# Causal attention of degree 4: part of the denominators summed by accumulating DMA, small transfers issued by SyncE

### What does this kernel compute?

```python
def polynomial_attention(q, k, v, degree, is_causal):   # degree = 4, N = 4096, H = 16, D = 32
    a = jnp.einsum('bhnd,bhmd->bhnm', q, k) ** degree
    if is_causal:
        a = jnp.tril(a)
    denom = jnp.sum(a, axis=-1, keepdims=True)
    return jnp.einsum('bhnm,bhmd->bhnd', a / denom, v)
```

### What does the change do?

The off-diagonal steps of the chunks 2 to 7 whose key block i has i % 3 == 1 (36 of the 144 steps of a group) get no denominator matmuls. Instead GpSimd issues a DMA of the step's powers (128 x 2048 fp32, 1 MB) into a tile power_sum in SBUF: the first of a chunk writes it, the others add to it, each after the one before has landed. At the last step of the chunk TensorE runs one denominator pass over power_sum. A power buffer that such a step filled is free once its numerators are done and its DMA has landed. The small transfers of the chunk ends and the weight loads, which GpSimd issued, are issued by SyncE, sorted by time with the loads of queries, keys and values.

```diff
--- before.py
+++ after.py
@@ -557,6 +557,7 @@
         den_packed = [sb(f"den_packed{i}", [P, PACK]) for i in range(2)]
         inv_packed = [sb(f"inv_packed{i}", [P, PACK]) for i in range(2)]
         att = [sb(f"att{i}", [P, CHUNK]) for i in range(2)]
+        power_sum = [sb(f"power_sum{i}", [P, HPG, CHUNK]) for i in range(2)]
         totals = [sb(f"totals{i}", [P, 2, CHUNK]) for i in range(2)]
         weights = keep["feed"][:, :].rearrange("p (k e) -> p k e", k=KT)
         first_att = keep["feed"][:, :].rearrange("p (g n) -> p g n", g=NG)
@@ -587,6 +588,8 @@
         inverse_loaded = [sem(f"inverse_loaded{i}") for i in range(2)]
         piece_ready = sem("piece_ready")
         totals_taken = sem("totals_taken")
+        sum_landed = [sem(f"sum_landed{i}") for i in range(2)]
+        sum_used = sem("sum_used")
         att_ready = sem("att_ready")
         att_stored = [sem(f"att_stored{i}") for i in range(2)]
         weights_loaded = sem("weights_loaded")
@@ -606,6 +609,8 @@
         on_act = sorted(by_act + diagonals)
         wider = [st for st in diagonals if st not in chunk_end]
         AP, MASKS = len(on_act), len(wider)
+        by_dma = [st for st in range(S) if st not in diagonals and steps[st][0] >= 2 and steps[st][1] % 3 == 1]
+        summed = [j for j in range(NCH) if any(steps[st][0] == j for st in by_dma)]
 
 
         def swap_after(j):
@@ -653,9 +658,18 @@
             if st in on_act:
                 wait(eng, act_powers, g * AP + up_to(on_act, st))
 
+        def wait_sum(eng, g, st):
+
+            par = steps[st][0] % 2
+            same = [m for m in by_dma if steps[m][0] % 2 == par]
+            wait(eng, sum_landed[par], (g * len(same) + up_to(same, st)) * 16)
+
         def wait_powers_free(eng, g, st):
 
-            wait(eng, step_used, g * S + (st - POWBUF // HALVES + 1))
+            before = st - POWBUF // HALVES
+            wait(eng, step_used, g * S + (before + 1))
+            if before in by_dma:
+                wait_sum(eng, g, before)
 
         def both(buf, st, count):
 
@@ -679,35 +693,90 @@
         w_out = keep["w_out"][:, :].rearrange("p (k e) -> p k e", k=KT)
         block = ctx.enter_context(nc.Block())
 
+        LAST_START = chunk_end[NCH - 2] + 1
+
         @block.sync
         def _(sp):
+            def load_queries(g, c):
+                wait(sp, q_free, g * NCH + (c + 1 - QBUF))
+                sp.sem_inc(load_open, 1)
+                for a, part in enumerate(Q_PARTS):
+                    if not (is_first(g) and c == 0):
+                        sp.dma_start(q_stack[c % QBUF][a * D:(a + 1) * D, :, :],
+                                     q_src[part, g, :, :, c * CHUNK:(c + 1) * CHUNK]).then_inc(q_loaded[c % QBUF], 16)
+
+            def load_keys(g, c):
+                wait(sp, kv_free, g * NCH + (c + 1 - NCH))
+                sp.sem_inc(load_open, 1)
+                sp.dma_start(v_grp[:, c * BPC:(c + 1) * BPC, :],
+                             v_src[g, :, c * BPC:(c + 1) * BPC, :]).then_inc(v_loaded[c], 16)
+                for a, part in enumerate(K_PARTS):
+                    if not (is_first(g) and c == 0):
+                        sp.dma_start(k_stack[c][a * D:(a + 1) * D, :, :],
+                                     k_src[part, g, :, :, c * CHUNK:(c + 1) * CHUNK]).then_inc(k_loaded[c], 16)
+
+            def pack(g, j):
+                par = j % 2
+                sp.wait_ge(totals_taken, g * NCH + (j + 1))
+                sp.sem_inc(load_open, 1)
+                for h in range(HPG):
+                    sp.dma_start(den_packed[par][h * D:(h + 1) * D, :],
+                                 totals[par][h * D:h * D + 1, 1, :].rearrange("o (a b) -> o a b", b=PACK)).then_inc(packed[par], 16)
+
+            def spread(g, j):
+                par = j % 2
+                sp.wait_ge(inverse_ready, g * NCH + (j + 1))
+                sp.sem_inc(load_open, 1)
+                sp.dma_start(inv_scr[par].rearrange("h (a b) -> (h a) b", b=PACK), inv_packed[par][:, :]).then_inc(inverse_stored[par], 16)
+                sp.wait_ge(inverse_stored[par], (g * (NCH // 2) + (j // 2 + 1)) * 16)
+                sp.sem_inc(load_open, 1)
+                for h in range(HPG):
+                    sp.dma_start(inv_den[par][h * D:(h + 1) * D, :],
+                                 inv_scr[par, h:h + 1, :].broadcast_to([D, CHUNK])).then_inc(inverse_loaded[par], 16)
+
+            def store(g, j):
+                sp.wait_ge(att_ready, g * NCH + (j + 1))
+                sp.sem_inc(load_open, 1)
+                sp.dma_start(att_dst[g, :, j * CHUNK:(j + 1) * CHUNK], att[j % 2][:, :]).then_inc(att_stored[j % 2], 16)
+
+            def load_weights(g, t):
+                wait(sp, surveyed, (g * 3 + t) * PIECES)
+                sp.sem_inc(load_open, 1)
+                sp.dma_start(weights[:, :, :], quarters[t][g]).then_inc(weights_loaded, 16)
+
+            ends = [(at - 2, pack, j) for j, at in enumerate(PACKED_AT)]
+            ends += [(at + 0.5, spread, j) for j, at in enumerate(PACKED_AT)]
+            ends += [(at + 0.5, store, j) for j, at in enumerate(NORMAL_AT)]
+            surveys = [(at - 9.5, load_weights, t) for t, at in enumerate(SURVEY_AT)]
+            after = [event for event in ends if event[0] >= LAST_START]
+            inside = [(at, stage, n, 0) for at, stage, n in ends if at < LAST_START]
+            inside += [(at, stage, n, 0) for at, stage, n in surveys]
+
+            def by_time(events):
+
+                return sorted(events, key=lambda event: event[0])
+
+            first = [(chunk_end[c - 2] + 1.5 if c > 1 else -20 + c, load_queries, c, 0) for c in range(NCH)]
+            first += [(chunk_end[c - 2] + 1.6 if c > 1 else -20 + c + 0.5, load_keys, c, 0) for c in range(NCH)]
+            later = [(chunk_end[c - 2] + 1.5 if c > 1 else (0.6 if c == 1 else LAST_START - S + 1.5), load_queries, c, 0) for c in range(NCH)]
+            later += [(LAST_START - S + BPC * c + BPC - 1 + WEIGH_LAG + 1.5, load_keys, c, 0) for c in range(NCH)]
+            later += [(at - S, stage, n, 1) for at, stage, n in after]
+
             def group(g):
-                for c in range(NCH):
...
+                for _, stage, n, back in by_time(inside + (first if is_first(g) else later)):
+                    stage(g - back, n)
 
             groups(sp, group)
-
 
             sp.wait_ge(att_stored[0], ((NG - 1) * (NCH // 2) + 1) * 16)
             sp.wait_ge(surveyed, 3 * PIECES * NG)
             sp.dma_start(first_att, att_scr.rearrange("(g p) n -> p g n", p=P)[:, :, 0:CHUNK]).then_inc(first_att_loaded, 16)
+            for _, stage, n in by_time(after):
+                if n < NCH - 1 or stage is store:
+                    stage(NG - 1, n)
             sp.wait_ge(first_att_loaded, 16)
+            for i in range(2):
+                sp.wait_ge(att_stored[i], NG * NCH // 2 * 16)
 
         @block.tensor
         def _(pe):
@@ -755,11 +824,21 @@
                 for hh in range(HPG):
                     mm = pe.matmul(sums_ps(j)[hh * D:(hh + 1) * D, 0, n0:], v_grp[:, i, hh * D:(hh + 1) * D],
                                    both(powers, st, POWBUF)[:, hh, n0:], start=(i == 0), stop=(st == chunk_end[j]))
+                if st in by_dma:
+                    mm.then_inc(step_used, 1)
 
             def denominators(g, st):
 
                 j, i = steps[st]
                 n0 = first_query(st)
+                if st in by_dma:
+                    return
+                if j in summed and st == chunk_end[j]:
+                    wait_sum(pe, g, max(m for m in by_dma if steps[m][0] == j))
+                    for hh in range(HPG):
+                        mm = pe.matmul(sums_ps(j)[hh * D:(hh + 1) * D, 1, :], ones[:, :], power_sum[j % 2][:, hh, :],
+                                       start=False, stop=False)
+                    mm.then_inc(sum_used, 1)
                 for hh in range(HPG):
                     mm = pe.matmul(sums_ps(j)[hh * D:(hh + 1) * D, 1, n0:], ones[:, :],
                                    both(powers, st, POWBUF)[:, hh, n0:], start=(i == 0), stop=(st == chunk_end[j]))
@@ -844,70 +923,28 @@
             pool.affine_select(out=triangle[:, :], in_=triangle[:, :], compare_op=ALU.is_ge, fill=0.0, base=0,
                                pattern=[[1, P]], channel_multiplier=-1).then_inc(triangle_ready, 1)
 
-            def pack(g, j):
...
-            events = []
...
+            def add_up(g, st):
+                j = steps[st][0]
+                mine = [m for m in by_dma if steps[m][0] == j]
+                wait_powers(pool, g, st)
+                if st == mine[0]:
+                    wait(pool, sum_used, g * len(summed) + (summed.index(j) - 1))
+                    pool.sem_inc(dma_open, 1)
+                    pool.dma_start(power_sum[j % 2][:, :, :], both(powers, st, POWBUF)).then_inc(sum_landed[j % 2], 16)
+                else:
+                    wait_sum(pool, g, mine[mine.index(st) - 1])
```

(17 more changed lines are left out.)

### What does the profiler show before the change?

One profiled execution on the slowest core, in us unless ns is written; L12 is line 12 of the kernel. 1 busy time (PEld: TensorE's weight loads), 2 busy tenths in 40 slices (PEclk: granted clock), 3 DMA queues, 4 the chain that ended last, 5 costly groups with the idle time before them and its releaser, 6 DMA issues. The chain is left out here.

```text
span 2998.3 us, 63589 instructions
## 1 busy us (share of the span) xinstructions
PE 2850.1 (95%) x25008; PEld 1346.6 (45%) x25008; DVE 2104.2 (70%) x2208; ACT 1736.6 (58%) x2204; POOL 467.2 (16%) x486
## 2 busy tenths in 40 slices
PE   6999889999999999999999995899999999999997
PEld 4888633334444334444444432344444444444443
DVE  4777678888988878888888884774546464555553
ACT  3767578888888888888888873522222222222221
POOL 2888821100211011100211000100000000000000
PEclk9999989999999999999999997999999999999999
DMA  4334441202321122110312003201011010101000
GB/s 156 104 110 115 115 105 49 72 16 51 81 61 48 27 65 71 48 41 27 88 54 72 23 10 106 87 22 43 1 43 43 1 43 0 43 1 43 0 15 15
DMA packets 170769, 158.36 MB, mean 53 GB/s; under 512 B 86096, under 2 KB 135744, under 8 KB 170496
## 3 DMA queue, kind: packets, MB, share of 16 engines
q1 hardware_dynamic: 152288, 112.27, 13.6%
q0 software_dynamic: 18208, 42.21, 4.4%
HBM read 111.97 MB, written 42.20 MB: 51 GB/s over the span
## 5 line engine op out<-in xcount | busy, mean ns | idle before, releaser
L825 ACT ACTIVATE squares<-pair_ps 128x1024 f32<-128x1024 f32 (+3 forms) x1152 | 1074.3, 963 | 210.3 <-PE pair_ps L736 189.3
L958 DVE TENSOR_TENSOR powers<-squares 128x2048 f32<-128x2048 f32 x404 | 914.4, 2286 | 161.0 <-ACT squares L825 158.2
L756 PE MATMUL pair_ps<-powers,v_grp 128*32 128x512 f32 (+3 forms) x4608 | 562.5, 559 | 18.6 <-ACT squares L825 16.4
L764 PE MATMUL pair_ps<-powers,ones 128*32 128x512 f32 (+3 forms) x4608 | 560.2, 557 | 0.0
L1304 ACT ACTIVATE silu<-ring,unscale 128x512 f32<-128x512 f32 x128 | 87.8, 686 | 534.8 <-PE ring L1201 534.8
L1201 PE MATMUL ring<-hT_mid,w_gate 128*128 128x512 f16 x1536 | 358.7, 384 | 21.4 <-DVE hid L1413 12.2
L1201 PE MATMUL ring<-hT_mid,w_up 128*128 128x512 f16 x1536 | 352.4, 379 | 0.0
L1215 PE MATMUL y_ps<-w_down,kept 128*128 128x512 f16 x1536 | 340.5, 382 | 10.6 <-DVE kept L1453 10.6
L1413 DVE SCALAR_TENSOR_TENSOR hid<-ring,unscale,silu 128x512 f32<-128x512 f32 x128 | 95.9, 749 | 297.2 <-ACT silu L1304 297.2
L736 PE MATMUL pair_ps<-q_stack,k_stack 128*32 128x512 f16 (+3 forms) x4096 | 295.5, 359 | 1.1 <-ACT squares L825 0.9
L736 PEld LDWEIGHTS pair_ps<-q_stack,k_stack 128*32 128x32 f16 x4096 | 120.1, 97 | 302.2 <-issue 272.6
(11 more groups left out here) (154 smaller groups left out, 3145.8 us busy)
## 6 DMA issues: line engine op xcount, KB each, us to landing
k_stack<-qk_scr SPq DMA_DIRECT2D x112, 128.0 KB, 4.7
x_in<-in_x SPq DMA_DIRECT2D x32, 256.0 KB, 3.0
v_scr<-v_out SPq DMA_DIRECT2D x32, 256.0 KB, 2.6
qk_scr<-qk_round SPq DMA_DIRECT2D x32, 256.0 KB, 2.6
qk_scr<-qk_rest SPq DMA_DIRECT2D x32, 256.0 KB, 2.8
first_q<-qk_scr SPq DMA_DIRECT2D x64, 128.0 KB, 3.4
v_grp<-v_scr SPq DMA_DIRECT2D x32, 256.0 KB, 5.0
q_stack<-qk_scr SPq DMA_DIRECT2D x64, 128.0 KB, 3.0
```

Of the source, the lines that this page charges most:

```text
L756: mm = pe.matmul(sums_ps(j)[hh * D:(hh + 1) * D, 0, n0:], v_grp[:, i, hh * D:(hh + 1) * D], both(powers, st, POWBUF)[:, hh, n0:], start=(i ...
L764: mm = pe.matmul(sums_ps(j)[hh * D:(hh + 1) * D, 1, n0:], ones[:, :], both(powers, st, POWBUF)[:, hh, n0:], start=(i == 0), stop=(st == ch ...
L825: act.activation(half(squares, u, SQBUF)[:, :, n0:], score_ps(u)[:, :, n0:], ACT.Square).then_inc(squares_ready, 1)
L958: dve.tensor_tensor(pw[:, :, :], sq[:, :, :], sq[:, :, :], ALU.mult).then_inc(dve_powers, 1)
```

### What were the times without the change?

| | |
|---|---|
| time, median of 3 runs | 3008.01 us (3005.38 to 3008.55) |
| the profiled execution's own time | 3000.15 us |
| its span | 2998.3 us |
| mean granted TensorE clock | 0.981 |
| TensorE matmul busy | 2850.1 us, 95% |
| VectorE busy | 2104.2 us, 70% |
| ScalarE busy | 1736.6 us, 58% |
| GpSimd busy | 467.2 us, 16% |
| of TensorE: numerators (L756) / denominators (L764) | 562.5 us / 560.2 us |
| DMA queue of GpSimd (q0) | 42.21 MB, 4.4% of 16 engines' span |
| DMA queue of SyncE (q1) | 112.27 MB, 13.6% of 16 engines' span |

### What was predicted before the run?

TensorE was taken to set the pace, with little slack on ScalarE and VectorE. 3008 - 103 (denominator passes) + 25 (uneven steps) + 10 (transfer chain) = 2940 us, expected between 2900 and 3110 us.

### Faster or slower?

Run time went up by 1.9%.

The changed kernel takes 3062.64 us (median of 4 runs, 3055.44 to 3070.68) against 3008.11 us before: ratio 1.0186, 95% interval 1.0173 to 1.0199. It is 54.5 us slower; 2940 us and a gain had been forecast.

A forecast was written before the change was run, and what follows sets the result against it.

The forecast's parts named there:

- TensorE sets the pace before, and 103 us of its work go: In the 4 head groups, 36 steps each lose a denominator pass and 6 chunks gain one: 103 us less, all on path.
- 25 us lost to uneven steps: Uneven steps (1.72, 2.58, 2.58 us) against three score buffers give back 25 us of the gain.
- A transfer every 8 us or so, hence only 10 us given back: Serial chain of 1 MB accumulating transfers: cadence between 6.6 and 10.5 us, taken as about 8, costing 10 us in long chunks.
- break-even: Nine chained transfers in the last chunk must fit in 75 us, a cadence of 8.6 us, to lose nothing.
- its rival: Add doubles data time, cadence 10 us or more, powers wait for buffers: +134 us, some 3140 us; chance of slower 0.40.
- Moving the small transfers to SyncE removes nothing from the path: Small transfers issued by SyncE: no time removed from the path, so no term in the sum.

### Why was the prediction wrong?

**Main cause.** An accumulating transfer of 1 MB in SBUF takes nearly twice the data time of a copy, and a chain of them, each started when the one before has landed, does not fit at one per three steps. With plain copies in place of the additions, everything else kept (the sum then holds one step only), the kernel took 2906.05 us instead of 3062.64 us. The 8 KB packets took 0.33 us as copies and 0.63 us as additions, the landing 4.9 us and 7.9 us, GpSimd's issue 0.53 us and 0.86 us. The transfers of one chunk followed each other every 8.2 us at the median, while the three steps between them should take 6.9 us. The loss reached the engines in two ways, both measured: power buffers held until their transfer landed (VectorE waited 121 us, with plain copies 1 us), and inverse denominators that came late behind the bulk traffic (75 us, with plain copies 7 us). The Trainium skill, page "Collectives: The Full Stack", section "The bandwidth ceiling: the fold count and why AG ≠ RS ≠ AR", says of a collective, ReduceScatter, that it runs at half of AllGather's rate because the add needs two source reads. The packets here agree with such a factor: 0.63 against 0.33 us is 1.9. No run here shows the two reads themselves.

**TensorE sets the pace before, and 103 us of its work go: right.** With plain copies the kernel was 99 us faster than the one before. The move of the small transfers to SyncE, run alone, gave 6 of these, so that leaving out the passes was worth 93 us.

**25 us lost to uneven steps: too much.** The kernel with plain copies leaves 103 - 93 = 10 us for them.

**A transfer every 8 us or so, hence only 10 us given back: this is the step that failed.** The additions cost 157 us against plain copies, not 10 us. The distance of two transfers had been bounded at 6.6 to 10.5 us from plain loads, with a break-even at 8.6 us, and the value taken lay near the low half. The median, 8.2 us, is close to it, but by luck. The load it was built on (5.8 us to landing) was the quickest of three groups of its size in the trace of the kernel before; the others were these:

```profile
feed<-in_w_gate POOLq DMA_DIRECT2D x4, 1024.0 KB, 7.6
feed<-in_w_up POOLq DMA_DIRECT2D x4, 1024.0 KB, 7.2
```

A copy inside SBUF was quicker than all three (4.9 us), and the doubled data time, which the prediction gave to its rival, came true; the two errors made up for each other. By an estimate from the runs, a copy's 4.9 us less the 1.9 us of a 2 KB transfer are 3.0 us of data time, and 3.0 us more make 7.9 us, the landing that was measured.

Wrong were two things. The distance is no constant: in the last chunk of each group but the fourth, the keys and values of the next group (6 MB) are loaded meanwhile. In the third group nine issues there spread over 1491.59 - 1418.94 = 72.7 us, 9.1 us each, and the DMA engines were busy for 0.89 of that time; in the fourth they spread over 64.4 us, 8.05 us each, at 0.65. The chunk took 96.1 us and 78.1 us. So beside the loads the DMA engines are nearly full, while without them they have room and it is the chain's serial order that binds: even then the quickest transfers followed each other after 7.5 us, more than the 6.9 us of three steps. No run took the loads away, but the kernel whose normalising product came three steps later shows the same pattern (9.1 to 9.5 us beside the loads, 8.2 us in the fourth group). (Where the transfers read a tile that nobody rewrites, those of the fourth group came 9.0 us apart, but most of their issues waited there for the powers and not for the transfer before.) The three loaded last chunks are 42 us of the 68 us that the attention lost; some 8 of the 42 are the late start of two groups that is told below. And the break-even was too high, since it priced only the chain: even at 8.05 us the last chunk was no faster than before (78.1 against 76.8 us). The prediction's rival (additions that double the data time, powers that wait for free buffers) was thus right in kind, though it asked for 9.3 to 10 us between transfers and the loss came at 8.2 us.

**"Moving the small transfers to SyncE removes nothing from the path": right of the move, blind to the traffic.** The move alone cost nothing. But the path from the sums to the inverse denominators is three transfers in series with the reciprocal between, and VectorE, which works in order, stands at the normalising product when they are late. From the reciprocal to that product there are four steps, about 9 us, for the last two transfers: a store of the inverses to HBM, and four loads of 64 KB, of which the last to land counts. With the move alone the store landed after 1.4 us and the four loads were complete 3.4 us after the first was issued. In the changed kernel it was 2.8 and 8.0 us, which is more than the steps give; with plain copies 1.4 and 6.2 us, which just fits (all medians, from the landings in the traces). The median over the four loads together, 2.0 us and 3.0 us, hides this, because the first two of them stay quick. With the product three steps later the kernel took 3030.14 us instead of 3062.64 us, so this is worth about 32 us, chunk 2's loss above all. The Trainium skill, page "DMA: Bandwidth & Descriptors", section "Queues, rings and completion order", says that a DMA engine takes turns between its queues packet by packet; the longer landings fit that, but no run here separates it from other reasons.

**No term for the clock.** After the gaps TensorE's matmuls ran at the lower of its two levels: eight numerators took 1.94 us after a gap of 2.79 us, against 1.05 us. The mean granted clock over the span fell from 0.981 to 0.966. What it cost shows against the kernel with plain copies, whose attention was 1438 - 1278 = 160 us shorter at a clock of 1.00: TensorE was idle for 139 us instead of 32 us, and its busy time for the same matmuls was 1298.58 us instead of 1245.70 us. So 107 us of the 160 are idle time and 53 us are matmuls at the lower level. This is a consequence of the waits and no cause beside them, but it adds half again to what they cost. The Trainium skill, page "TensorE: Matmul & The Clock Gate", Part 1, tells of a gate that halves the clock after idleness, and this trace agrees: 1.94 us against 1.05 us after the gap.

**Holding the buffers is not the cause by itself.** When the transfers read another tile and no buffer waited for them, the kernel still took 3041.94 us: the chain was as slow (8.3 us from one transfer to the next), and TensorE waited 56.8 us for its end at the pass over the sum.

**Spacing matters more than the number of transfers.** With every fourth step's powers summed by DMA instead of every third's, 9.4 us from one transfer to the next, the kernel took 2968.76 us and was 1.25% faster than before. With every third step's again but none in the last chunk of a group, which makes as many transfers, it took 3052.65 us. In that kernel the last chunk was as before, but the chunks 2 to 4 took 23 us longer than in the changed one, with more waiting for the inverses (92.7 us); that part is unexplained. So is a gap at the jump back into the group loop: TensorE's first matmuls of the third and fourth group were 2.5 and 1.9 us late with no releaser shown, and 5.6 and 6.4 us after the change. In each of these gaps the trace has packets of 8 and 16 KB on the queues that carry instructions, so that loading code beside the bulk traffic may be the reason; no run tests it.

### What carries over to other kernels?

Moving work from the bounding engine to an accumulating DMA needs a rate check first: take the data time of a copy of its size twice, add the fixed part of a landing and the time to the next issue (some 0.6 us here), and compare it with the time between two of them as it will be after the gain, at the moment when the other loads run. Then look for small transfers with a deadline on the same DMA engines, and give them more steps; of several that are waited for together, the last to land counts and not their median. A chain whose links took 8.2 us where the steps gave 6.9 us turned a gain of 3%, as plain copies showed it, into a loss of 2%, and one slot more (every fourth step instead of every third) kept 1.25% of it.

### What did the runs show of the hardware?

- An accumulating SBUF to SBUF transfer of 1 MB landed after 7.9 us at the median (6.9 to 12.9 us), a plain one in its place after 4.9 us; GpSimd's issue took 0.86 us against 0.53 us.
- A chain of such additions, one at a time, kept the 16 DMA engines busy for 0.65 of the time with hardly any other traffic; with the loads of 6 MB beside it the share was 0.89 and the links took 9.1 us instead of 8.05 us.
- Four loads of 64 KB issued one behind the other were complete 8.0 us after the first issue beside the accumulating transfers, 6.2 us beside plain ones of the same size and 3.4 us without either (medians).
- A gap of 2.8 us in TensorE's work was followed by matmuls at half the clock (1.94 us instead of 1.05 us for eight).
